# A two-layer transformer kernel: order at the stage entries, one tile turned early, one expert's weights split a stage earlier

**Profiler page.** The page is one execution under the profiler, slowest core; times in us unless marked ns, Lnnn a source line. Parts: engine busy times, 40 slices in busy tenths (PEclk is TensorE's granted clock), DMA queues, the critical chain, the costliest instruction groups (busy, mean ns, idle before and its releaser), DMA issues. The chain is left out here.

```text
span 1809.9 us, 33702 instructions
## 1 busy us (share of the span) xinstructions
PE 1634.1 (90%) x12767; PEld 848.5 (47%) x12767; DVE 1184.5 (65%) x2084; ACT 883.4 (49%) x1563; POOL 507.8 (28%) x567
## 2 busy tenths in 40 slices
PE   5799999797999996999997999688897999999997
PEld 3433333263333332555553445355554556666564
DVE  4688997466898955888865777798352233333377
ACT  3456776444567754666653666467321122222232
POOL 4535500162653001011101000188154111111155
PEclk9899999899999998999998999799898999999999
DMA  6011000110100001000001999843013763646344
GB/s 242 13 36 37 25 2 2 35 60 13 48 28 11 2 1 47 18 18 12 1 1 50 353 347 362 301 161 121 25 51 118 254 225 131 199 163 201 113 128 140
DMA packets 73648, 185.19 MB, mean 102 GB/s; under 512 B 11034, under 2 KB 14456, under 8 KB 71312
## 3 DMA queue, kind: packets, MB, share of 16 engines
q1 hardware_dynamic: 61728, 151.30, 23.7%
q0 software_dynamic: 9648, 29.12, 5.7%
q10 hardware_dynamic: 2112, 2.62, 0.4%
HBM read 193.33 MB, written 56.40 MB: 138 GB/s over the span
## 5 line engine op out<-in xcount | busy, mean ns | idle before, releaser
L838 ACT ACTIVATE attn_prob<-attn_ps_t 128x512 f32<-128x512 f32 x576 | 312.5, 595 | 162.3 <-PE attn_ps_t L786 160.9
L862 DVE TENSOR_REDUCE attn_mx<-attn_ps_s 128x2 f32<-128x1024 f32 (+3 forms) x304 | 342.6, 1162 | 41.0 <-PE attn_ps_s L767 39.0
L2160 PE MATMUL sparse_ps_g<-wgate,sparse_xT 128*128 128x352 f16 x1128 | 186.6, 316 | 1.6 <-DVE sparse_xT L2228 1.6
L799 PE MATMUL attn_ps_o<-attn_prob,V 128*32 128x256 f32 x2304 | 177.4, 390 | 0.0
L2243 DVE TENSOR_TENSOR sparse_hT<-sparse_ps_h,sparse_hT 128x384 f16<-128x384 f32 x47 | 26.2, 558 | 188.5 <-ACT sparse_hT L2208 188.5
L2160 PEld LDWEIGHTS sparse_ps_g<-wgate,sparse_xT 128*128 128x128 f16 x1128 | 111.1, 99 | 64.2 <-DVE sparse_xT L2228 2.1
L1294 PE MATMUL lin_ps_z<-arena,lin_xT 128*128 128x512 f16 x576 | 134.0, 383 | 1.0 <-DVE lin_xT L1430 0.6
L1013 PE MATMUL ffn_ps_fc<-wfcT,fxT 128*128 128x512 f16 x512 | 121.3, 387 | 4.3 <-PEq L110 4.3
L2214 ACT ACTIVATE y<-sparse_ps_y 128x512 f32<-128x512 f32 x47 | 28.1, 597 | 197.0 <-DMA y_d<-y 112.1
L1044 PE MATMUL ffn_ps_y<-wprojT,ffn_hT 128*128 128x512 f16 x512 | 119.1, 381 | 0.0
L786 PE MATMUL attn_ps_t<-arena,KT 64*128 64x256 f16 x1152 | 112.3, 273 | 6.8 <-ACT attn_prob L838 4.5
(11 more groups left out here) (325 smaller groups left out, 3140.6 us busy)
## 6 DMA issues: line engine op xcount, KB each, us to landing
wgate<-gate_d SPq DMA_DIRECT2D x47, 1408.0 KB
wdown<-down_d SPq DMA_DIRECT2D x47, 768.0 KB
lin_sp_raw<-in_L_ffn_w_gate_up_dram SPq DMA_DIRECT2D x56, 352.0 KB, 5.3
gate_d<-lin_sp_parts SPq DMA_DIRECT2D x56, 352.0 KB, 4.8
y_d<-y SPq DMA_DIRECT2D x47, 256.0 KB, 4.9
down_d<-lin_sp_parts SPq DMA_DIRECT2D x42, 256.0 KB, 5.4
lin_sp_raw<-in_L_ffn_w_down_dram SPq DMA_DIRECT2D x28, 256.0 KB, 5.8
wprojT<-in_L_ffn_w_fc_dram SPq DMA_DIRECT2D x8, 512.0 KB, 9.2
```

What stands on the lines that cost most here:

```text
L799: last = pe.matmul(ps_o[32 * jj:32 * jj + 32, 256 * half:256 * half + 256], V[:, kt, 4 * jg + jj, :], prob[(2 * q + jj // 2) % 4][:, half, ...
L838: act.activation(prob[g % 4][:, par, :, :], ps_t[:, (2 * g + par) % 3, :, :], ACT.Exp, scale=HD ** -0.5).then_inc(exp_done, 1)
L862: dve.tensor_reduce(mx[x % 2][:, c, :, at:at + per], ps_s[:, 2 * (r % 2):2 * (r % 2) + 2, 0:per * n].rearrange("p e (h k) -> p e h k", k=n ...
L2160: last = pe.matmul(ps_g[u][n][rows, :], xT[u][:, a, k, rows], w, start=(k == 0 and i == 0), stop=(k == KC - 1 and i == 2), skip_group_chec ...
```

**Old kernel.**

| | before |
|---|---|
| median of 3 runs (lowest to highest) | 1813.05 (1812.16 to 1813.52) |
| the profiled execution | 1811.66 |
| its span | 1809.9 |
| PE busy | 1634.1 (90%) |
| DVE busy | 1184.5 (65%) |
| ACT busy | 883.4 (49%) |
| POOL busy | 507.8 (28%) |

**Reference program.**

```python
# 1: causal attention, 32 query heads and 8 key/value heads of width 16, rope
q, k, v = x @ wq, x @ wk, x @ wv            # then rope on q and k, k and v repeated 4 times
out = softmax(where(causal, q @ k.T / sqrt(16), -inf)) @ v @ wo
# 2: ternary feed-forward, width 2048
bitlinear(x, w) = absmax_quant(layer_norm(x)) @ (sign(round(w / mean(abs(w)))) * mean(abs(w))).T
out = bitlinear(gelu(bitlinear(x, w_fc)), w_proj)
# 3: linear attention, 16 heads of width 32
k = q = elu(x @ Wqk + bqk); v = silu(x @ Wv + bv); u = silu(x @ Wu + bu)
kv = einsum('bhnd,bhne->bhde', k, v); out = (u * layernorm(q @ kv, g, b)) @ Wo + bo
# 4: 16 experts of width 352, top 2 by softmax(x @ gate_w.T), and a shared expert of width 704
out = sum_e combine[:, e] * (silu(g_e) * u_e) @ w_down[e] + shared(x)
# after each of the four: x = layernorm(x + out)
```

**Patch.** Five things change, and all arithmetic stays as it was.

- Projections' entries: in batch 1, TensorE projects the 512 query columns of tile 0 before it turns tile 1 (it turned tile 1 first). ScalarE's `weights` step moves one step later, behind the cast of tile 1. GpSimd's `early_root` moves one step later, behind the low part of tile 1. The constant columns of V are written for batch 0 alone.
- Ternary stage: it loads, splits and stores the 7 pieces of expert 0, one for every second tile, with a ring of three buffers.
- Ternary stage: near its end it also turns tile 0 of its own result into `m.lxT`, which lies over the masks and rope tables that are no longer needed.
- Linear stage: tile 0 comes from `m.lxT`, so that its first product needs no turn in this stage; tile 1 is turned at the entry. It splits 13 experts (91 pieces) instead of 14 (98), beginning one step earlier.
- Linear stage: the four bias rows are cast and split one at a time rather than in one instruction, and VectorE instead of GpSimd clears the rows that the bias loads wait for.

```diff
--- before.py
+++ after.py
@@ -325,6 +325,10 @@
                         after(pe, xt_evac, t - there - 1)
                         turn_rows(pe, early_rows(u), xn[n], m).then_inc(early_turned, 1)
 
+                def turn(t, u):
+                    if t != 1 or not there:
+                        xt(t, u)
+
                 def proj(t, u):
                     after(pe, xt_evac, t - there + 1)
                     after(pe, rope_done, t)
@@ -336,6 +340,8 @@
                         last = products(pe, out, lambda k: rows_of(t)[:, 0, k, :],
                                         lambda k: rows_of(t)[:, 1, k, :], lambda k: m.wqkv_h[:, k, at:at + size],
                                         lambda k: m.wqkv_l[:, k, at:at + size], KC)
+                        if there and t == 0 and n == 0:
+                            xt(1, 1)
                     last.then_inc(proj_done, 1)
 
                 def tr(t, u):
@@ -362,7 +368,7 @@
                     if b == 0 and t == TB - 2:
                         xt(TB, 0)
 
-                unrolled(TB, [(1, of(xt)), (0, of(early_turn)), (2, of(proj)), (3, of(sums)), (3, of(tr)), (3, of(next_xt))])
+                unrolled(TB, [(1, of(turn)), (0, of(early_turn)), (2, of(proj)), (3, of(sums)), (3, of(tr)), (3, of(next_xt))])
 
             @block.scalar
             def _(act):
@@ -400,7 +406,7 @@
                 def vals(t, u):
                     act.wait_ge(proj_done, t + 1)
                     if t == 0:
-                        act.wait_ge(init_done, 3)
+                        act.wait_ge(init_done, 3 - b)
                     act.activation(V[:, t, :, 0:HD], ps_v[:, 0:KV].rearrange(
                         "p (h d) -> p h d", d=HD), ACT.Copy, scale=1.0 / WS).then_inc(v_done, 1)
 
@@ -427,7 +433,7 @@
                     if b == 0 and t == TB - 2:
                         xhi(TB, 0)
 
-                unrolled(TB, [(0, of(xhi)), (0, of(weights)), (0, of(high)), (2, of(vals)), (2, of(qhi)), (2, of(next_xhi)), (3, of(evac))])
+                unrolled(TB, [(0, of(xhi)), (1, of(weights)), (0, of(high)), (2, of(vals)), (2, of(qhi)), (2, of(next_xhi)), (3, of(evac))])
 
             @block.vector
             def _(dve):
@@ -436,8 +442,9 @@
                 dve.wait_ge(halves, 2)
                 for u in range(2):
                     dve.memset(stack[u][:, HQ:HB, 3 * HD:3 * HD + 1], -1.0).then_inc(init_done, 1)
-                dve.memset(V[:, :, :, HD + 1:32], 0.0)
-                dve.memset(V[:, :, :, HD:HD + 1], 1.0).then_inc(init_done, 1)
+                if b == 0:
+                    dve.memset(V[:, :, :, HD + 1:32], 0.0)
+                    dve.memset(V[:, :, :, HD:HD + 1], 1.0).then_inc(init_done, 1)
 
                 def weights(t, u):
                     if b == 0 and t == 0:
@@ -545,7 +552,7 @@
                 def keys(t, u):
                     pool.wait_ge(rot_done, t + 1)
                     if t == 0:
-                        pool.wait_ge(init_done, 3)
+                        pool.wait_ge(init_done, 3 - b)
                         if b == 0:
                             pool.wait_ge(half_done, 1)
                     pool.tensor_tensor(pad[:, :], m.minus_half[:, :], m.minus_half[:, :], ALU.add)
@@ -568,7 +575,7 @@
                     if b == 0 and t == TB - 2:
                         xlo(TB, 0)
 
-                unrolled(TB, [(0, of(xlo)), (2, of(rotate)), (2, of(keys)), (2, of(next_xlo)), (0, of(early_root))])
+                unrolled(TB, [(0, of(xlo)), (2, of(rotate)), (2, of(keys)), (2, of(next_xlo)), (1, of(early_root))])
 
 
 def score_pairs(qt, jg):
@@ -979,12 +986,14 @@
         whole_done, square_done, var_done, rstd_done = f.sems("whole_done square_done var_done rstd_done")
         y_done, r_done = f.sems("y_done r_done")
         turn_done, high_done, low_done = f.sems("turn_done high_done low_done")
+        split = ExpertSplit(f, m, d, 3, 0, FFN_EXPERTS, 0)
+        of_piece = lambda fn, eng: (lambda t: fn(eng, t // 2) if t % 2 == 0 and t // 2 < split.count else None)
         X_TURN, H_TURN = 3, 5
         order = []
         for s in range(NT + H_TURN):
             if 0 <= s - H_TURN < NT:
                 order += [(s - H_TURN, c) for c in range(KC)]
-            if EARLY <= s - X_TURN < NT:
+            if EARLY <= s - X_TURN <= NT:
                 order += [(s - X_TURN, None)]
         turn = {e: n for n, e in enumerate(order)}
 
@@ -997,7 +1006,8 @@
                     w = d["L1_attn_" + ("Wqk", "Wv", "Wu", "Wo")[i]]
                     sp.dma_start(raw[t % 4][:, :], w[k * P:(k + 1) * P, :]).then_inc(raw_in[t % 4], 16)
 
-                unrolled(NT, [(0, next_layer)])
+                unrolled(NT, [(0, next_layer), (0, of_piece(split.load, sp)), (4, of_piece(split.store, sp))])
+                split.wait_stored(sp)
 
             @block.tensor
             def _(pe):
@@ -1023,6 +1033,13 @@
                     after(pe, low_done, n - 1)
                     turn_rows(pe, ps_t[n % 2], xn[t % 2], m).then_inc(turn_done, 1)
 
+                def next_xt(t):
+                    if t == NT - 1:
+                        n = turn[NT, None]
+                        pe.wait_ge(ln_r.s_used, 1)
+                        after(pe, low_done, n - 1)
+                        turn_rows(pe, ps_t[n % 2], m.X[:, 0, :], m).then_inc(turn_done, 1)
+
                 def ht(*chunks):
                     def fn(t):
                         pe.wait_ge(q_h.s_clipped, t + 1)
@@ -1048,7 +1065,7 @@
                     return fn
 
                 unrolled(NT, [(4, fc(0, 1)), (H_TURN, ht(0)), (4, fc(2)), (H_TURN, ht(1)), (4, fc(3)), (H_TURN, ht(2)),
-                              (H_TURN, proj(0)), (H_TURN, ht(3)), (H_TURN, proj(1)), (X_TURN, xt), (H_TURN, proj(2, 3))])
+                              (H_TURN, proj(0)), (H_TURN, ht(3)), (H_TURN, proj(1)), (X_TURN, xt), (X_TURN + 1, next_xt), (H_TURN, proj(2, 3))])
 
             @block.scalar
             def _(act):
@@ -1076,6 +1093,12 @@
                     after(act, fc_done, (t - 1) * NB)
                     act.activation(xT[t % 2][:, 0, :, :], ps_t[n % 2][:, :, :], ACT.Copy).then_inc(high_done, 1)
 
+                def next_xhi(t):
+                    if t == NT - 1:
+                        n = turn[NT, None]
+                        act.wait_ge(turn_done, n + 1)
+                        act.activation(m.lxT[:, 0, :, :], ps_t[n % 2][:, :, :], ACT.Copy).then_inc(high_done, 1)
+
                 def hhi(*chunks):
                     def fn(t):
                         for c in chunks:
@@ -1097,7 +1120,7 @@
                     act.activation(m.w1[:, i, 0, k, :], raw[t % 4][:, :], ACT.Copy, scale=WS).then_inc(w1h_done, 1)
 
                 unrolled(NT, [(4, gelu(0, 1)), (H_TURN, hhi(0)), (4, gelu(2)), (H_TURN, hhi(1)), (4, gelu(3)), (H_TURN, hhi(2)),
-                              (4, square), (H_TURN, hhi(3)), (X_TURN, xhi), (4, h_norm), (0, next_high)])
+                              (4, square), (H_TURN, hhi(3)), (X_TURN, xhi), (X_TURN + 1, next_xhi), (4, h_norm), (0, next_high), (2, of_piece(split.high, act))])
 
             @block.vector
             def _(dve):
@@ -1122,6 +1145,13 @@
                     dve.wait_ge(high_done, n + 1)
                     dve.tensor_tensor(xT[t % 2][:, 1, :, :], ps_t[n % 2][:, :, :], xT[t % 2][:, 0, :, :],
                                       ALU.subtract).then_inc(low_done, 1)
+
+                def next_xlo(t):
+                    if t == NT - 1:
+                        n = turn[NT, None]
+                        dve.wait_ge(high_done, n + 1)
+                        dve.tensor_tensor(m.lxT[:, 1, :, :], ps_t[n % 2][:, :, :], m.lxT[:, 0, :, :],
+                                          ALU.subtract).then_inc(low_done, 1)
 
                 def h_mean(t):
                     u = t % 2
@@ -1169,7 +1199,7 @@
                                              ALU.mult, ALU.subtract).then_inc(w1l_done, 1)
 
                 unrolled(NT, [(H_TURN, h_clip), (6, residual), (0, x_stats), (H_TURN, hlo(0)), (6, norm), (H_TURN, hlo(1)), (4, h_mean),
-                              (H_TURN, hlo(2)), (1, next_low), (4, h_var), (H_TURN, hlo(3)), (1, x_norm), (X_TURN, xlo)])
+                              (H_TURN, hlo(2)), (1, next_low), (3, of_piece(split.low, dve)), (4, h_var), (H_TURN, hlo(3)), (1, x_norm), (X_TURN, xlo), (X_TURN + 1, next_xlo)])
 
             @block.gpsimd
             def _(pool):
@@ -1189,6 +1219,7 @@
                 unrolled(NT, [(0, x_root), (6, lambda t: ln_r.root(pool, t, t % 2)), (4, h_root)])
 
 
+FFN_EXPERTS = 1
 FCH = [(0, P), (P, P), (2 * P, FE - 2 * P)]
 LAST = slice(0, FCH[2][1])
 PIECES = KC + len(FCH)
@@ -1321,7 +1352,9 @@
             "xh_done xl_done xt_done z_done e_done tanh_done relu_done k1_done")
         k_done, v_done, u_done, kv_done, kt_done, kth_done, ktl_done, kvh_done, kvl_done = f.sems(
             "k_done v_done u_done kv_done kt_done kth_done ktl_done kvh_done kvl_done")
```

(51 more changed lines are left out.)

**After the run.** Run time stayed within half a per cent, down by 0.41%.

The changed kernel takes 1804.78 us (median of 6 runs, 1801.48 to 1808.43) against 1812.61 (1808.87 to 1813.52): 7.8 us less, ratio 0.9959 with a 95% interval of 0.9947 to 0.9972. The profiled execution was its longest, 1808.43 us with a span of 1806.6, against 1811.66 and 1809.9 before. So the two traces show 3.3 of the 7.8 us, and what follows reads stretches of a stage in them, not the totals.

The account below looks back on a forecast made before the run. TensorE was taken to set the pace inside the ternary and linear stages, leaving gains at the joints: 4 + 4.3 + 1.5 + 6.5 - 0.6 = 15.7 us off, to 1797.3, rounded to 1798 us, range 1793 to 1805.

Parts of the forecast that it names:

- Batch 0's entry: Projections, batch 0: with tile 1 cast ahead of the weights, the first product starts at 14.2 instead of 18.22, about 4 us won.
- Batch 1's entry: Projections, batch 1: with the product first, VectorE's early statistics and normalizations hold the rope, to about 365 from 369.30: 4.3 us.
- The two entries in the sum: Projections of both batches: 4 us and 4.3 us, both counted in full in the forecast's sum.
- Linear stage's first product 1.5 us earlier: Linear stage's entry: its first product, at 978.22 before, moves about 1.5 us up.
- 0.6 us for this: Ternary stage: the extra turn of tile 0 costs TensorE 0.6 us, subtracted from the gains.
- Linear stage's end: Before the next stage: seven pieces fewer let the DMA drain end before TensorE; idle falls from 10.98 to 4.5 us, 6.5 won.
- they should fit there: Ternary stage: the moved pieces fit, with DMA at 0.06, VectorE at 41.37 and ScalarE at 31.79 of 50 us.
- The strongest counter-case: Ternary stage: each of seven pieces delays TensorE's work some 3 us on VectorE, joints give little; 1818 us, slower given 0.02.

**Why the prediction was wrong: the gain was half of what was forecast.**

The forecast was 15 us off, to 1798 us; measured were 7.8 us off, to 1804.78 (ratio 0.9959, 0.9947 to 0.9972). **The main cause of what was gained is the order at the two entries of the projections**: with that part alone put into the kernel before, it took 0.9970 (0.9959 to 0.9981) of the time before, some 5.4 us less, where 8.3 had been forecast for them. **The main cause of what was missing is a new wait in the linear stage**, made by the change itself: its expert pieces are split one step earlier, and ScalarE works through five of them before tile 0's exponential. The same kernel with the pieces behind the exponential, and spread over 15 tiles, had neither this wait nor the old idle end and took 0.9930 (0.9913 to 0.9946): some 5 us less by the ratios, and 5.7 us less in the linear stage's own stretch (180.7 against 186.4 us from its first product to the next stage's).

**Batch 0's entry, forecast 4 us: right at the entry.** The first product was forecast at 14.2 us and came at 14.43, as the cast of tile 1 no longer stands behind the weights. The first attention starts 4.1 us earlier.

**Batch 1's entry, forecast 4.3 us: right at the entry.** The forecast said that VectorE's early statistics would then hold the first rope, rather than TensorE. The rope came 4.6 us earlier against the stage's start, at once behind VectorE's clip.

**The two entries in the sum, forecast 8.3 us: mis-sized.** The forecast added both in full, as if all that follows kept its length. In the changed kernel's trace the block of batch 1 began 3.1 us earlier, its last turn of x stood 6.8 us earlier, and the ternary stage's first product 3.9 us; in six more traces with the same code up to there that product came 5.0 to 6.7 us earlier. By time the two entries alone were worth some 5.4 us (3.4 to 7.4 by the interval). Part of the loss goes with TensorE's clock: over the last 59 us of the attention it was granted 0.94 in the changed kernel and 1.00 before. What puts the low stretches there was not tried.

**Linear stage's first product 1.5 us earlier: right for what it named, and no gain.** From the ternary stage's last product to the linear stage's first product it was 7.2 us and is 5.2. But the turn moved into the ternary stage, which with the turn and no expert took 274.7 and 275.6 us from its first to its last product in two runs, against 273.4 without the turn. The forecast had 0.6 us for this, and 1.3 and 2.2 were measured.

**Linear stage's end, forecast 6.5 us: the number came, the reason failed.** The forecast said that seven of 98 pieces fewer are 13 us of DMA time, so that the pieces drain before TensorE ends, and it estimated 4.5 us of idle time. The idle time did fall from 10.98 to 3.40 us, but by luck and not for that reason: with seven pieces fewer and the old place in the order, it fell only to 8.80 us: the last piece was done 181.1 us behind the stage's first product against 184.3. Pieces are handed out by tile, so the last ones are split in the last tile's step, however many there are, and the last evacuations of the stage stand behind them in ScalarE's and VectorE's order. The stores hold it little: where the last piece came last, the stage's next product started 1.6 to 1.7 us behind VectorE's last instruction, and 0.9 us behind it where it did not. With the old place in the order the removal won 3.1 us of the stage (184.5 us from its first product to the next stage's, against 187.6 with all 98), and the place gave more: 91 pieces over 15 tiles were done at 173.2 us, while 98, split one step early as in the changed kernel, ended at 183.3 us. 98 pieces over 15 tiles were not tried. In the changed kernel the idle time was short for a second reason, which is no gain: TensorE ended 6.5 us late.

**What the forecast left out, and the step that failed: an earlier split was taken to cost nothing.** The diff moves the split one step up in ScalarE's order, and the forecast gave it no term. ScalarE works in order: five pieces, 1.55 us of waiting for a load among them, then the table load of 1.28 us, formerly hidden behind TensorE's products, then the exponential. TensorE waited 4.52 us in place of 0.48, and the twelve products behind it took 5.28 us in place of 2.75, with a granted clock of 0.54 in the 6 us behind the wait. Together 6.6 us, and TensorE's last turn came 182.4 us behind the stage's first product, 6.5 later than before (175.9). With only the split put back to its later place the wait was 0.48 us, the products took 2.75 and the last turn came at 175.0. So 6.5 of the 7.6 us that the shorter idle end won were lost again at the entry: from the stage's first product to the next stage's it takes 186.4 us, and took 187.5. The Trainium skill says the same of the order (Perfetto Trace Analysis, "Tensor Engine Instruction": ScalarE, VectorE and GpSimd are strict first-in, first-out, TensorE alone may pull a weight load ahead), and the trace agrees: the exponential, whose products had ended at 987.00, started at 990.65, behind the pieces and the table load.

**Ternary stage, forecast "they should fit there": right inside, wrong at its entry.** The inner tiles stayed at 16.0 us each. But the first gelu came 9.65 us behind the first product instead of 7.5; it was 7.6 without the moved expert, and 9.96 with the pieces a step later. ScalarE's split of the first piece ahead of that gelu takes 0.77 us of it. The likely reason of the rest, read from the trace and not tried alone, is the loads of the pieces, which alternate with those of the rows that ScalarE casts ahead of that gelu. The Trainium skill (DMA: Bandwidth & Descriptors, "Issuing engines are not separate DMA queues") states that DMAs started by ScalarE, SyncE or GpSimd run on the same 16 engines and interleave; with the pieces one step later, ScalarE's casts of the rows waited 1.93 and 0.94 us for their loads, which fits it. So the moved expert brought 3.1 us in the linear stage with the late split and cost 2.1 in the ternary stage; by the time it can't be seen (0.9949 with it, 0.9952 without).

**The strongest counter-case, VectorE held up at each piece for 3 us: did not happen.** No inner tile grew.

**What to carry to other kernels.**

When background work is moved up in an in-order engine's program, look at what first stands behind it in the stage's first tile: its waits for loads, and a table load, come in front of the one result that the bottleneck waits for, and the price here was that wait and then a stretch at the low clock. Keep the work behind the first critical result and end it one tile early instead; in this kernel that single choice was worth 5.7 us of the linear stage, and some 5 us of the whole. How long the background stream drained was set here by the step in which its last pieces were handed out more than by the number of pieces: compare the last piece with the bottleneck's last instruction, and take away from the later of the two.

**What the runs showed of the hardware that was not expected.**

An idle wait of TensorE cost more than its length. After 4.52 us of waiting the following twelve products took 5.28 us instead of 2.75, at a granted clock of 0.54; with all 98 pieces split one step early the wait was 7.45 us and they took 5.04; where the wait was 0.48 or 0.49 us they took 2.75. Low stretches also fall differently from one trace to the next where the code is the same. In the changed kernel's the mean granted clock of the attention's last 59 us was 0.94, against 1.00 in the kernel before, and from the projections' last turn to the ternary stage's first product 2.9 of 6.8 us were given back; in six more kernels with the same code there it was 1.6 to 1.7 in four, 1.9 and 2.9 in the others. That is part of why its trace shows only 3.3 of the 7.8 us.

Changing ScalarE's table cost 1.3 us: the last piece's cast ended at 989.33, the load took 1.28 us, and the exponential started at 990.65. The Trainium skill (ScalarE: Activation LUTs, "What ACT_TABLE_LOAD costs") gives about 1283 ns for the load, which this trace bears out, and a further 1380 ns of drain, 2.66 us in all for a switch; here 20 ns on either side of the load is all that shows, and the measurement decides.

The experts' stage, which no kernel here touches, took from 301.2 to 306.5 us between its first and its last gate product in the eight traces, so a difference of 5 us between two single traces is no evidence; the readings above go by stretches inside a stage, and by timed ratios.
